# A fused Mamba-2 block and mixture of experts on one core: start-up loads and constants in the order of their first use, one wait per first use

### What is the reference?

```python
def attn(x, in_proj_w, conv_w, conv_b, dt_bias, A_log, D, norm_w, out_proj_w):
    zxbcdt = jnp.einsum('bld,ed->ble', x, in_proj_w)
    z, xBC = zxbcdt[..., :512], zxbcdt[..., 512:1280]
    dt = softplus(zxbcdt[..., 1280:] + dt_bias)
    xBC = silu(causal_depthwise_conv(xBC, conv_w) + conv_b)      # 4 taps
    x_ssm, Bm, Cm = split(xBC)                                   # 512, 128, 128
    dA = dt * -jnp.exp(A_log)
    # y[l] = sum over s <= l of (C[l] . B[s]) exp(sum of dA over s+1..l) dt[s] x_ssm[s]
    y = ssm(x_ssm, dt, dA, Bm, Cm) + x_ssm * D[:, None]
    yg = y * silu(z)
    y = yg * rsqrt(mean(yg * yg) + EPS) * norm_w
    return jnp.einsum('ble,de->bld', y, out_proj_w)

def ffn(h, gate_w, w_gate, w_up, w_down, sh_gate, sh_up, sh_down):
    scores = softmax(h @ gate_w.T)
    topk_w, topk_idx = top_k(scores, 6)                          # weights then add up to 1
    buf = rows of h gathered by expert, at most 768 for each expert
    eo = (silu(buf @ w_gate[e].T) * (buf @ w_up[e].T)) @ w_down[e].T
    return scatter_add(eo * topk_w) + shared_swiglu(h, sh_gate, sh_up, sh_down)

x = x + layernorm(attn(layernorm(x), ...))
x = x + layernorm(ffn(layernorm(x), ...))
```

### What was edited?

The start of the program is reordered. SyncE loads the first batch, then `win`, the small parameters `hpar` and `convp`, the second batch, then the other weights, and the other 14 batches as a third load of x. The semaphores are split to match (`ld_par`, `ld_x2`). GpSimd builds the identity and `neghalf` first, and does the factors of the first normalization among the constants. PE, ACT and DVE enter round 0 after waits only for what it uses; the waits for the rest, the exponential of `A_log`, and the scaling of `wo` stand at the start of round 1. Six semaphores of the decay products become one that counts to six a batch. The core of the diff:

```diff
--- before.py
+++ after.py
@@ -75,8 +75,7 @@
 
 FIRST = dict(
     tensor=dict(a_xT_ps=1, a_xbc0_ps=1, a_xbc1_ps=1, a_xbc2_ps=1, a_z0_ps=1, a_z1_ps=1, a_dt_ps=1, a_G_ps=1,
-                a_cum_ps=1, a_cumT_ps=1, a_dec0_ps=1, a_dec1_ps=1, a_dec2_ps=1, a_dec3_ps=1, a_dec4_ps=1,
-                a_dec5_ps=1, a_xs0_ps=1, a_y0_ps=1, a_out0_ps=1, a_xs1_ps=1, a_y1_ps=1, a_out1_ps=1, a_ms_ps=1,
+                a_cum_ps=1, a_cumT_ps=1, a_dec_ps=6, a_xs0_ps=1, a_y0_ps=1, a_out0_ps=1, a_xs1_ps=1, a_y1_ps=1, a_out1_ps=1, a_ms_ps=1,
                 a_hT_ps=1, a_lg_ps=1, a_pos_ps=1),
     scalar=dict(a_xT=1, a_tap0=2, a_tap1=2, a_tap2=2, a_hi=1, a_Gm=1, a_exp0=2, a_exp1=2, a_exp2=2, a_exp3=2,
                 a_exp4=4, a_exp5=4, a_xs0=1, a_xs1=1, a_sp=3, a_ldt=1, a_xn=2, a_hx=2, a_sq=1, a_hT=1, a_e64=3,
@@ -110,7 +109,7 @@
 
         S = {name: sem(name) for name in ROUND}
 
-        ld_x0, ld_x1, ld_w, ld_small, ld_c = (sem("ld_" + n) for n in "x0 x1 w small c".split())
+        ld_x0, ld_x1, ld_x2, ld_w, ld_par, ld_small, ld_c = (sem("ld_" + n) for n in "x0 x1 x2 w par small c".split())
         st_x, st_y = sem("st_x"), pair("st_y")
         sc_x = [sem(f"sc_x{r}") for r in range(HRING)]
         ld_gu, ld_dn, ld_xg, sc_y = (pair(n) for n in "ld_gu ld_dn ld_xg sc_y".split())
@@ -364,18 +363,20 @@
         def _(sp):
             sp.dma_start(x_all[:, 0:TPB * DM].rearrange("p (t d) -> p t d", d=DM),
                          T["x"][0:SEQ].rearrange("(t p) d -> p t d", p=P)).then_inc(ld_x0, 16)
-            sp.dma_start(hpar[:], T["hpar"][None, :, :].to_broadcast([P, 3, NH])).then_inc(ld_small, 16)
-            sp.dma_start(convp[:], T["convp"]).then_inc(ld_small, 16)
+            sp.dma_start(win[:], T["win"]).then_inc(ld_w, 16)
+            sp.dma_start(hpar[:], T["hpar"][None, :, :].to_broadcast([P, 3, NH])).then_inc(ld_par, 16)
+            sp.dma_start(convp[:], T["convp"]).then_inc(ld_par, 16)
+            sp.dma_start(x_all[:, TPB * DM:2 * TPB * DM].rearrange("p (t d) -> p t d", d=DM),
+                         T["x"][SEQ:2 * SEQ].rearrange("(t p) d -> p t d", p=P)).then_inc(ld_x1, 16)
             sp.dma_start(normw[:], T["normw"]).then_inc(ld_small, 16)
             sp.dma_start(dsk[:], T["dsk"]).then_inc(ld_small, 16)
             sp.dma_start(wo[:], T["wo"]).then_inc(ld_small, 16)
             sp.dma_start(wg[:], T["wg"]).then_inc(ld_small, 16)
-            sp.dma_start(win[:], T["win"]).then_inc(ld_w, 16)
-            sp.dma_start(x_all[:, TPB * DM:].rearrange("p (t d) -> p t d", d=DM),
-                         T["x"][SEQ:].rearrange("(t p) d -> p t d", p=P)).then_inc(ld_x1, 16)
+            sp.dma_start(x_all[:, 2 * TPB * DM:].rearrange("p (t d) -> p t d", d=DM),
+                         T["x"][2 * SEQ:].rearrange("(t p) d -> p t d", p=P)).then_inc(ld_x2, 16)
             sp.dma_start(wsu[:], T["wsu"]).then_inc(ld_c, 16)
             sp.dma_start(wsd[:], T["wsd"]).then_inc(ld_c, 16)
-            sp.wait_ge(const_pool, 2)
+            sp.wait_ge(const_pool, 3)
             for e in range(NE):
                 sp.dma_start(x_rows[1 + e * CAP:1 + (e + 1) * CAP].rearrange("(p j) c -> p j c", p=P), blank
                              ).then_inc(st_x, 16)
@@ -482,26 +483,35 @@
         @block.gpsimd
         def _(pool):
             start(pool, "gpsimd")
+            def first_factors(b):
+
+                need(pool, "a_nm", b)
+                pool.tensor_tensor(a_rs[:], a_ve[:], neghalf[:], ALU.pow).then_inc(S["a_nr"], 1)
+                need(pool, "a_nr", b, 1)
+                pool.tensor_tensor(a_nb[:], a_nm[:], a_rs[:], ALU.mult).then_inc(S["a_nr"], 1)
+
+            pool.memset(ident[:], 0.0)
+            pool.memset(neghalf[:], -0.5).then_inc(const_pool, 1)
             pool.memset(blank[:, :, 0:TOK], 0.0)
             pool.iota(blank.bitcast(I32)[:, :, TOK], pattern=[[1, CAPT]], base=NT, channel_multiplier=CAPT
                       ).then_inc(const_pool, 1)
             pool.memset(we1[0][:], 0.0)
             pool.memset(we1[1][:], 0.0).then_inc(const_pool, 1)
-            pool.memset(ident[:], 0.0)
+            pool.wait_ge(const_pool, 3)
+            pool.affine_select(out=ident[:], in_=ident[:], compare_op=ALU.not_equal, fill=1.0, base=0,
+                               pattern=[[-1, P]], channel_multiplier=1).then_inc(const_pool, 1)
             pool.memset(cnt_i[:, NE:], 0)
             pool.memset(ones[:], 1.0)
-            pool.memset(neghalf[:], -0.5)
             pool.memset(base16[:], 0.0)
             pool.memset(tiny[:], 1e-30)
             pool.memset(lg[:, :, NE:], NONE)
+            for i in range(2):
+                pool.memset(dA3[i][:], 0.0)
+            first_factors(0)
             pool.memset(mask4[:], 0.0)
             pool.memset(pick[:], 0.0)
-            for i in range(2):
-                pool.memset(dA3[i][:], 0.0)
             pool.memset(ones16[:], 1.0).then_inc(const_pool, 1)
-            pool.wait_ge(const_pool, 3)
-            pool.affine_select(out=ident[:], in_=ident[:], compare_op=ALU.not_equal, fill=1.0, base=0,
-                               pattern=[[-1, P]], channel_multiplier=1)
+            pool.wait_ge(const_pool, 5)
             pool.affine_select(out=tri[:], in_=ones[:], compare_op=ALU.is_ge, fill=0.0, base=0,
                                pattern=[[1, P]], channel_multiplier=-1)
             pool.affine_select(out=ident16[:], in_=ones[:], compare_op=ALU.is_equal, fill=0.0, base=0,
@@ -512,7 +522,7 @@
             pool.affine_select(out=base16[:], in_=base16[:], compare_op=ALU.not_equal, fill=1.0, base=-1,
                                pattern=[[0, NE]], channel_multiplier=1)
             for i in range(3):
-                pool.wait_ge(const_pool, 3 + i)
+                pool.wait_ge(const_pool, 5 + i)
                 pool.affine_select(out=pick[:], in_=pick[:], compare_op=ALU.not_equal, fill=1.0, base=-i * LANE,
                                    pattern=[[-1, NH], [0, P]], channel_multiplier=1).then_inc(const_pool, 1)
             pool.affine_select(out=tri_strict[:], in_=ones[:], compare_op=ALU.is_gt, fill=0.0, base=0,
@@ -550,11 +560,8 @@
             def mamba(n):
                 scatter_slots(n, 0)
                 b = batch(n, 0)
-                if b is not None:
-                    need(pool, "a_nm", b)
-                    pool.tensor_tensor(a_rs[:], a_ve[:], neghalf[:], ALU.pow).then_inc(S["a_nr"], 1)
-                    need(pool, "a_nr", b, 1)
-                    pool.tensor_tensor(a_nb[:], a_nm[:], a_rs[:], ALU.mult).then_inc(S["a_nr"], 1)
+                if b:
+                    first_factors(b)
                 scatter_slots(n, 1)
                 b = batch(n, 3)
                 if b is not None:
@@ -682,10 +689,8 @@
             def rotate(out, in_):
                 return nc.tensor.transpose(out, in_, ident[:])
 
-            pe.wait_ge(const_pool, 7)
+            pe.wait_ge(const_pool, 4)
             pe.wait_ge(ld_w, 16)
-            pe.wait_ge(ld_small, 96)
-            pe.wait_ge(const_dve, 1 + XT)
 
             def transposed(out, src):
 
@@ -791,7 +796,7 @@
                 b = batch(n, 2)
                 if b is not None:
                     need(pe, "a_conv0", b + 1)
-                    cum_to_first(1, bank[7]).then_inc(S["a_dec1_ps"], 1)
+                    cum_to_first(1, bank[7]).then_inc(S["a_dec_ps"], 1)
                 b = batch(n, 3)
                 if b is not None:
                     if b == 15:
@@ -912,24 +917,28 @@
                 if b is not None:
                     need(pe, "a_parts", b)
                     need(pe, "a_xs0", b)
-                    cum_to_first(3, bank[0]).then_inc(S["a_dec3_ps"], 1)
+                    cum_to_first(3, bank[0]).then_inc(S["a_dec_ps"], 1)
                 b = batch(n, 0)
                 if b is not None:
                     project(0, bank[7]).then_inc(S["a_xbc0_ps"], 1)
                 b = batch(n, 1)
                 if b is not None:
                     need(pe, "a_dtx", b + 1)
-                    cum_to_second(0, bank[2]).then_inc(S["a_dec4_ps"], 1)
+                    cum_to_second(0, bank[2]).then_inc(S["a_dec_ps"], 1)
                     need(pe, "a_bias", b)
-                    cum_to_second(1, bank[3]).then_inc(S["a_dec5_ps"], 1)
-                    cum_to_first(2, bank[6]).then_inc(S["a_dec2_ps"], 1)
+                    cum_to_second(1, bank[3]).then_inc(S["a_dec_ps"], 1)
+                    cum_to_first(2, bank[6]).then_inc(S["a_dec_ps"], 1)
                     if b in (0, 1, 2):
                         need(pe, "a_zs0", b)
                     need(pe, "a_lg", b - 3)
-                    cum_to_first(0, bank[5]).then_inc(S["a_dec0_ps"], 1)
+                    cum_to_first(0, bank[5]).then_inc(S["a_dec_ps"], 1)
                 side(n, 1)
 
             for n in range(21):
+                if n == 1:
+                    pe.wait_ge(const_pool, 9)
+                    pe.wait_ge(ld_small, 64)
+                    pe.wait_ge(const_dve, 1 + XT)
```

(39 more changed lines are left out.)

### What did one profiled run look like?

The page is one execution under the profiler, slowest core; times in us unless marked ns, Lnnn a source line. Parts: engine busy times, 40 slices in busy tenths (PEclk is TensorE's granted clock), DMA queues, the critical chain, the costliest instruction groups (busy, mean ns, idle before and its releaser), DMA issues.

```text
span 1178.8 us, 22321 instructions
## 1 busy us (share of the span) xinstructions
PE 1047.4 (89%) x5681; PEld 798.5 (68%) x5698; DVE 642.7 (55%) x1829; ACT 552.7 (47%) x1196; POOL 771.5 (65%) x698
## 2 busy tenths in 40 slices
PE   4899999999999789994999999999998999999820
PEld 3788888887878677784667666667575667666620
DVE  2789999999999843211333344333333343343287
ACT  2888888878878634321232333233232233333132
POOL 4244446888888787775263877665565685776576
PEclk9999999999999898997999999999999999999875
DMA  9999999411112123333586999898797999997555
GB/s 330 414 414 414 415 412 326 163 68 68 69 62 74 68 90 118 129 129 136 148 178 167 204 217 228 186 218 192 163 207 159 203 215 211 196 213 151 98 185 195
DMA packets 136419, 230.86 MB, mean 196 GB/s; under 512 B 14880, under 2 KB 113312, under 8 KB 136224
## 3 DMA queue, kind: packets, MB, share of 16 engines
q1 hardware_dynamic: 94528, 168.88, 42.7%
q0 software_dynamic: 41824, 61.21, 26.3%
HBM read 91.58 MB, written 138.44 MB: 195 GB/s over the span
## 4 chain that ended last, share of the span: by engine, by line
PE 46%; issue 2%; DVE 2%; POOL 2%; ACT 1%; DMA 1%; DVEq 0%; ACTq 0%; POOLq 0%; SPq 0%
PE bank L680 28%; PE bank L972 8%; PE bank L977 6%; PE bank L683 5%; POOL x_rows L539 1%; POOL c_rs L666 1%; ACT cn L1281 0%; DVE c_st L1313 0%; DVE cacc L1594 0%; DVE fin L1603 0%; DMA xg<-x_rows 0%; DMA x_rows<-hx,slot_i 0%; DVE c_nm L1321 0%; DMA out<-fin 0%; DVE xgT L1536 0%
## 5 line engine op out<-in xcount | busy, mean ns | idle before, releaser
L623 POOL DMA_INDIRECT y_rows<-eo,rowid x220 | 341.0, 1550 | 205.2 <-issue 98.1
L680 PE MATMUL bank<-xgT,we_all 128*128 128x384 f32 (+1 forms) x1104 | 300.1, 427 | 4.0 <-DVE xgT L1536 2.6
L680 PEld LDWEIGHTS bank<-xgT,we_all 128*128 128x128 f32 x1104 | 177.6, 189 | 94.1 <-issue 8.1
L539 POOL DMA_INDIRECT x_rows<-hx,slot_i x192 | 199.9, 1041 | 58.6 <-issue 53.9
L680 PE MATMUL bank<-xT,win 128*128 128x256 f32 x640 | 151.4, 384 | 0.0
L1545 DVE TENSOR_TENSOR hid<-sg,bank 128x512 f32<-128x512 f32 x64 | 44.0, 688 | 176.1 <-PE bank L680 176.1
L680 PEld LDWEIGHTS bank<-xT,win 128*128 128x128 f32 x640 | 118.3, 193 | 14.3
L1337 DVE SCALAR_TENSOR_TENSOR acc<-bank,convp,acc 128x253 f32<-128x253 f32 (+2 forms) x288 | 116.1, 472 | 5.7 <-ACT acc L1108 5.6
L1256 ACT ACTIVATE eo<-bank,wrow 128x256 f32<-128x256 f32 x128 | 53.6, 470 | 135.8 <-PE bank L977 121.4
L972 PE MATMUL bank<-we_all,hid 128*128 128x256 f32 x440 | 106.7, 382 | 2.1 <-DVE eo L1566 2.1
L972 PEld LDWEIGHTS bank<-we_all,hid 128*128 128x128 f32 x440 | 84.1, 191 | 28.4 <-issue 2.5
(11 more groups left out here) (199 smaller groups left out, 1812.9 us busy)
## 6 DMA issues: line engine op xcount, KB each, us to landing
x_rows<-we_all SPq DMA_DIRECT2D x64, 963.0 KB, 24.7
xg<-x_rows SPq DMA_DIRECT2D x64, 481.5 KB, 3.9
we_all<-in_we SPq DMA_DIRECT2D x64, 368.0 KB, 4.3
y_rows<-we_all SPq DMA_DIRECT2D x2, 4864.0 KB, 46.2
we_all<-in_we SPq DMA_DIRECT2D x64, 128.0 KB
yb<-y_rows SPq DMA_DIRECT2D x32, 256.0 KB, 3.1
we<-in_we SPq DMA_DIRECT2D x128, 48.0 KB
xg<-x_rows SPq DMA_DIRECT2D x28, 160.5 KB, 4.1
```

The source lines that it names most:

```text
L539: pool.indirect_dma_start(x_rows, bass.IndirectOffsetOnAxis(ap=slot_i[f % HRING][:, k:k + 1], axis=0), hx[f % HRING][:, k // TOPK, :], Non ...
L623: pool.indirect_dma_start(y_rows[par], bass.IndirectOffsetOnAxis(ap=idx[:, j:j + 1], axis=0), src[:, j, :], None, bounds_check=YROWS - 1, ...
L680: return nc.tensor.matmul(out, lhsT, rhs, start=first, stop=last)
```

### How fast was the old version?

| | |
|---|---|
| median of 3 runs | 1189.06 us |
| runs | 1188.03 to 1189.62 us |
| profiled execution, own time | 1180.47 us |
| its span in the profile | 1178.8 us |
| PE (matmul) busy | 1047.4 us (89%) |
| GpSimd (POOL) busy | 771.5 us (65%) |
| VectorE (DVE) busy | 642.7 us (55%) |
| ScalarE (ACT) busy | 552.7 us (47%) |
| mean granted TensorE clock | 0.959 |

### What was expected?

The DMA-bound fill was taken to release the first scatter, and GpSimd to bound from there to the last. The fill's earlier end alone counted: about 1.8 us less, 1187.2 us, range 1184.8 to 1189.8 us.

### Faster or slower?

The kernel now needs 0.51% more time.

The changed kernel is slower. In 22 runs of each it took 1189.41 us (median; 1184.72 to 1194.13), the kernel before 1187.38 us (1174.49 to 1191.26); the ratio is 1.0051 with a 95% interval of 1.0029 to 1.0074. The means are 1184.7 and 1189.4 us, 0.40% apart.

What follows compares the result with a forecast made beforehand.

Steps and rivals of the forecast that it cites:

- the early start meets the fill: Round 8, GpSimd's first scatter: an earlier pipeline only arrives earlier and waits 7 to 9 us for the x_rows fill.
- run 6 to 8 us ahead: Not a numbered run: the lead the prediction expected of the pipeline from the second batch on, 6 to 8 us.
- the fill would end 1.8 us earlier: Fill of x_rows, DMA-bound: using idle DMA time in the first 6 us ends it about 1.8 us earlier.
- GpSimd is the bound behind the first scatter: First to last scatter: GpSimd's waits, 200 to 560 us, are single rows of about 2 us or less; the rest its scatters.
- The way to the other side that was named, the clock: Round 8 stall: PE idles some 6 us, its clock drops, more is lost than gained: 1192 us; chance of slower 0.10.

### Why was the prediction wrong?

The prediction gave 1187.2 us, 0.15% faster, and put 10% on a loss of over 0.2%. The kernel became 0.5% slower (1.0029 to 1.0074), though 1189.41 us lies within the stated range. That is luck in part: the sum began from 1189.06 us, the median of three runs of the kernel before, and in 22 runs that kernel took 1187.38 us.

**That the early start meets the fill: right, with sizes too small.** The prediction said that the pipeline would run 6 to 8 us ahead and lose it in round 8, where GpSimd's first scatter waits 7 to 9 us for the whole fill of `x_rows` (the scratch in HBM that is filled with rows for "no token"). The lead was 9.8 us (GpSimd arrived at 174.1 instead of 183.9 us), and the wait 12.60 us instead of 1.81 us. With about a third of this fill left out in both kernels, the changed one was 8.7 us faster (1177.38 against 1186.12 us); so this is where the intended gain went.

**That the fill would end 1.8 us earlier: wrong.** It was worked out from idle DMA time in the first 6 us. That idle time only moved: 0.80 MB more had been moved by 6 us, and 0.75 MB less in the 3 us after that, while the engines ran dry behind `win`. The first scatter came at 186.74 us, 1.0 us later than before, and at 186.50 us with the new load order but the old late start. So no profile shows anything of the 1.8 us, the whole gain that the sum had. Why the fill ended up to 1 us later rather than at the same time, no run shows.

**That GpSimd is the bound behind the first scatter, so that this stretch keeps its length: wrong, and this is the main cause.** The step read small waits of GpSimd in one profile and took the work between them as fixed. From the first to the last scatter it took 373.4 us in the profile after and 363.9 us in the one before. What failed is that the product of M and Gm (128x1024) on DVE has two durations. Where it is through before GpSimd is well into its own such product, it takes 1.21 us and the round about 24.4 us; GpSimd is then the bound, and DVE waited for it 3.7 us between 200 and 300 us in the kernel before. Where it is held up, it takes 3.41 us beside GpSimd's 2.38 us, the round takes mostly 25 to 27 us, and the bound is DVE: it was busy for 48.83 of the 50 us from 200 us on, and GpSimd waited 12.3 us for its products `yg` between 200 and 560 us, instead of 3.4 us. The profile before had five rounds of 23.7 to 24.4 us behind the first scatter, that after had none below 25.1 us. The profile before held the sign of it: from its fifth such round on this product took 3.4 to 4.1 us. Putting one wait into the changed kernel, so that GpSimd starts this product after DVE has ended its own, brought two rounds of 25.8 and 27.3 us, then rounds of 24.4 to 24.5 us, and 1178.99 us, with a stall of 12 us and the fall of the clock still in place. So the changed kernel is slower because it loses its lead at the fill and then goes on with DVE held up by GpSimd in every round, as its profile shows and the times of its other runs suggest.

The Trainium skill, in the page "SBUF — State Buffer", section "Who interferes with whom", says that a DVE instruction with two inputs in SBUF and a GpSimd instruction that reads SBUF contend for a shared read interface, that this is an exclusive lock, and that the order of issue decides who is blocked. The trace agrees where DVE's row starts 0.06 us behind: its product ended 1.09 us after GpSimd's. Twice, though, DVE's row started 0.64 or 0.56 us ahead and its product took 4.11 or 4.04 us; what held it there is open.

What the runs say of the size is inferred from their times, since each profile shows one run. Of 22 runs of the kernel before 5 took 1174.5 to 1176.7 us, the rest 1183.1 to 1191.3 us with a mean of 1187.4 us. The changed kernel has nothing like the first group (22 runs from 1184.7 us, mean 1189.4 us). Of the 4.7 us between the means over all runs (1184.7 and 1189.4 us), 2.0 us is the difference to that second group, of which the later end of the fill (1.0 us in the two profiles) may be a part; the other 2.7 us is that the quicker runs no longer occur. The gap between the groups is not always empty: in 58 later runs of the kernel before 22 took 1173.2 to 1180.0 us, two 1182.2 to 1182.5 us, and the rest 1183.85 us and more. The two profiles, 11.3 us apart in span, compare a run of before with partly short rounds to one of after without any.

**The way to the other side that was named, the clock: it happened, but is only a part.** The prediction said that PE would idle some 6 us and give back more than was gained, 1192 us. PE idled 9.06 us, the granted clock was 0.50 from 190 to 195 us and 0.60 from there to 200 us, and the product on DVE came 2.3 us later than before in the first round behind the stall (209.2 against 206.9 us), behind GpSimd's instead of ahead of it. With 16 extra matmuls that kept PE at work for the first 7 us of the stall, 3 of 12 runs took 1174.2 to 1180.1 us, which may mean that the clock is one of the things that decide who comes first; but the clock still fell to 0.67 from 195 to 200 us, and the profiled run had the long rounds. A low clock is not needed for them: with 32 extra matmuls it was 1.00 from 180 to 205 us, and with the shorter fill there was neither stall nor fall of the clock, and in all three profiles the product on DVE took 3.4 us in the first round behind the first scatter. A late start does not rule them out either: with the early start taken out and the rest of the change kept, the kernel took 1182.67 us, 0.9985 of the kernel before (0.9945 to 1.0025), and 4 of 12 runs were below 1180 us, but the profiled one had the long rounds. So the early start is needed for the loss, but not for long rounds in a single run. What tips a single run, and so why the early start tips all of them, is open.

The Trainium skill, in "TensorE: Matmul & The Clock Gate", section "Part 1: The HAM clock gate (the "warmup" mystery)", describes the two levels of 1.2 and 2.4 GHz and a hardware monitor that chooses between them by how busy PE has been. The granted clock was 1.00 from 180 to 185 us and 0.54 from 185 to 190 us, and PE had no work from 182.4 us on, which agrees with that.

### What carries over to other kernels?

Before starting a pipeline earlier, look for the fixed events that it runs into, here a fill of scratch memory limited by bandwidth: the gain ends there unless the event moves too, and with the shorter fill the same change was worth 8.7 us. Small waits of one engine do not fix the length of a stretch: look at how little idle time its neighbours have, and whether one of their instructions has two durations. Where the runs of a kernel fall into groups 1% apart, as 1175 and 1188 us here, compare one instruction's duration round by round; it shows which engine meets which other, and one profile shows only one run. A wait that keeps two such instructions on DVE and GpSimd apart can pay for itself: here one wait, of 0.8 us in one round, took the changed kernel from 1.0051 to 0.9964 of the kernel before (1189.4 to 1179.0 us).

### What did the runs show of the hardware?

- A product of 128x1024 float32 with both inputs in SBUF takes 1.21 us on DVE alone and 3.41 us when it starts 0.06 us behind a like one of GpSimd (2.38 us). When GpSimd starts 0.65 us behind, its own takes 2.78 us instead of 2.38 us and DVE keeps its 1.21 us; but once, at a start 0.64 us behind, DVE took 4.11 us and GpSimd 2.38 us.
- A shorter wait need not help: with the shorter fill, and so without its wait of 1.8 us, the kernel before took 1183.5 to 1188.6 us in ten runs, and with the whole fill 13 of 35 runs were below 1180 us.
- Loading large data first used the DMA engines hardly better in sum: in the first 12 us they moved 3.01 MB before and 3.11 MB after.
